# Graph-network kernel: gathered chunks moved to the front, their gathers written out, the second pass started on slabs that are still on chip

## The diff under test

The 12 gathered chunks are now the first (0 to 11), and chunks 12 to 67 are counted. The loop over the turns of gathers is gone: all 288 gathers of a pass are written out, each reads its row numbers where they lie, and the copies are gone. The first pass no longer stores its last four slabs. The second pass begins with these four (chunks 64 to 67), which are still on chip, and goes on with chunks 12 to 63; the loads of its first four slabs are gone. Its first two steps no longer wait for all seven blocks of the mean: the columns of a block are multiplied as soon as it is split. VectorE takes the first half of a block's split ahead of the next block's mean, and the second half behind it.

```diff
@@ gather_x, GpSimd
-                with pool.Fori(1, GTURNS + 1) as i:
-                    turn = turn_of(i, p)
+                for turn in range(GTURNS):
                     for k in range(GB):
 
-                        pool.wait_ge(gath.used, turn * GB + k + 1)
-                        pool.nop(nofuse=True)
-                        nc.gpsimd.tensor_copy(row_now[:, k * GT:(k + 1) * GT],
-                                              row_index[:, bass.ds((i - 1) * CT + k * GT, GT)]).then_inc(gath.index, 1)
-                        pool.wait_ge(gath.index, turn * GB + k + 1)
-                        pool.nop(nofuse=True)
+                        pool.wait_ge(gath.used, (p * GTURNS + turn) * GB + k + 1)
                         for t in range(k * GT, (k + 1) * GT):
+                            at = turn * CT + t
                             pool.indirect_dma_start(
                                 row_of(t), None, x3_tables[p],
-                                bass.IndirectOffsetOnAxis(ap=row_now[:, t:t + 1].bitcast(U32), axis=0),
+                                bass.IndirectOffsetOnAxis(ap=row_index[:, at:at + 1].bitcast(U32), axis=0),
                             ).then_inc(gath.rows[k], 16)
@@ stores and loads of the slabs
             def store_counts(c, k, i):
+                if isinstance(c, int) and c >= NCC - SLABS:
+                    return
...
-            for k in range(SLABS):
-
-                sp.wait_ge(slab_stored[k], 16 * (last_in(k) // SLABS + 2))
-                sp.wait_ge(count1.multiplied, last_in(k) + 1 + SLABS)
-                load_counts(k, k)
-
...
             def reload(c, k, i):
                 if is_first(c, SLABS):
+
+                    sp.wait_ge(slab_stored[k], 16 * (NCC // SLABS))
                     return
                 sp.wait_ge(count2.multiplied, c + 1)
-                load_counts(c, k)
+                load_counts(c - SLABS, k)
@@ TensorE between the passes and at the start of the second
-            pe.wait_ge(count1.done, 1)
-            for c in range(NC):
+            def turn_mean(c):
...
-            pe.wait_ge(split2.bottom, NC)
+            pe.wait_ge(count1.done, 1)
+            turn_mean(0)
+            turn_mean(1)
+            for c in range(NC):
+                if c + 2 < NC:
+                    turn_mean(c + 2)
+
+                pe.wait_ge(split2.bottom, c + 1)
+                for first in range(2):
+                    multiply(first, slabs[first], 4 + first, D, c * C, (c + 1) * C, count2.multiplied)
 
             def spread_chunk(c, k, i):
-                pe.wait_ge(slab_loaded[k], 16 * (i + 1))
-                pe.wait_ge(count2.collected, c + 1)
                 turn = turn_of(i, 1)
...
+                if not is_first(c, 2):
+                    if not is_first(c, SLABS):
+                        pe.wait_ge(slab_loaded[k], 16 * i)
+                    pe.wait_ge(count2.collected, c + 1)
+                    multiply(c, slabs[k], 4 + k % 2, D, 0, NT // 2, count2.multiplied)
+                    if turn is not None and k == GB:
+                        put_gathered(count2, turn, c + 1, D)
+                    multiply(c, slabs[k], 4 + k % 2, D, NT // 2, NT, count2.multiplied)
@@ VectorE between the passes
             mean_chunk(0)
             for c in range(NC):
+                rest_of_mean(c)
                 if c + 1 < NC:
                     mean_chunk(c + 1)
-                split_mean(c)
+                bottom_of_mean(c)
```

More of the change, by code:

```diff
@@ L63 @@
 NCC = NCH - GTURNS
-GT0 = NCC * CT
+GTILES = GTURNS * CT
 ROOM = 15616
@@ L69 @@
 assert NC * C == NT and (NG * GE - E) < GE and NW * W <= AW and N + WIN <= AW and NQ * QT <= NTILE
-assert (NCC - 1) // SLABS - 1 == GTURNS and GB < SLABS and CT % GT == 0 and WIN <= CW and GT0 < NREAL
+assert (NCC - 1) // SLABS - 1 == GTURNS and GB < SLABS and CT % GT == 0 and WIN <= CW and NTP - NREAL < CT
 assert N < FAR and HOTS * KW >= QT * 2 * KB and NQW * QW <= AW and CW <= P and CT % OLT == 0 and SPANS[0][1] <= BL
@@ L114, in bass_gnn @@
         key = sb("key", [P, NTP])
-        row_index = sb("row_index", [P, GTURNS * CT], I32)
-        row_now = sb("row_now", [P, CT], I32)
+        row_index = sb("row_index", [P, GTILES], I32)
         low_now = sb("low_now", [P, 2, CT], F16)
         key_now = sb("key_now", [P, 2, CT])
-        place_key = sb("place_key", [CW, NCH])
+        place_key = sb("place_key", [CW, SLABS + NCC])
         any_i = sb("any_i", [1, 1], I32)
         n_group_i = sb("n_group_i", [1, NQP], I32)
-        chunk_i = sb("chunk_i", [1, NCH], I32)
+        chunk_i = sb("chunk_i", [1, SLABS + NCC], I32)
+        gathered_i = sb("gathered_i", [1, GTURNS], I32)
         first = sb("first", [P, NG])
@@ L321, in __init__ @@
                 self.rows = [sem(f"{name}_rows{k}") for k in range(GB)]
-                self.index = sem(f"{name}_index")
                 self.hot = sem(f"{name}_hot")
@@ L449, in gathered_adds @@
             return (p + (i > 0)) * GTURNS + 1 if turn is None else turn + 1 + (k == GB)
-        def last_in(k):
-            return range(k, NCC, SLABS)[-1]
         def is_first(c, n=1):
@@ L1066, in _ @@
             nc.vector.memset(low[:, NQ * QT:NTP], 0.0)
-            nc.vector.memset(key[:, NQ * QT:NTP], -FAR)
-            nc.vector.memset(row_index[:, NTILE - GT0:], 0)
+            nc.vector.memset(key[:, NQ * QT:NTP], 0.0)
             nc.vector.memset(base[:, NQ:NQP], float(N))
@@ L1143, in _ @@
                                     ALU.mult)
-            nc.vector.tensor_copy(chunk_i[:, :], chunk_base[0:1, :])
+            nc.vector.tensor_copy(chunk_i[:, SLABS:], chunk_base[0:1, GTURNS:])
+            nc.vector.tensor_copy(chunk_i[:, 0:SLABS], chunk_base[0:1, NCH - SLABS:])
+            nc.vector.tensor_copy(gathered_i[:, :], chunk_base[0:1, 0:GTURNS])
             dve.wait_ge(s_src_turned, 1)
@@ L1153, in _ @@
             step(last)
-            nc.vector.tensor_copy(row_index[:, 0:NTILE - GT0], src_i[:, GT0:NTILE])
+            nc.vector.tensor_copy(row_index[:, :], src_i[:, 0:GTILES])
             step(nc.vector.tensor_scalar(low_i, src_i, P - 1, None, ALU.bitwise_and))
-            nc.vector.tensor_reduce(place_key[:, :], picked, AX_X, ALU.add)
+            nc.vector.tensor_reduce(place_key[:, SLABS:], picked[:, GTURNS:, :], AX_X, ALU.add)
+            nc.vector.tensor_reduce(place_key[:, 0:SLABS], picked[:, NCH - SLABS:, :], AX_X, ALU.add)
             step(nc.vector.tensor_tensor(src_less, src_i, low_i, ALU.subtract))
@@ L1173, in _ @@
             nc.vector.tensor_scalar(any_i[:, :], any_wide[0:1, :], 1.0, None, ALU.add)
-            counted_q = NCC * CP
+            gq = GTURNS * CP
             for t, (a, b) in enumerate(SPANS):
-                part = key_by[:, 0:counted_q, t]
+                part = key_by[:, gq:, t]
                 nc.vector.tensor_scalar(part, part, -float(a), float(NT), ALU.add, ALU.mult)
[L1179 to L1182, removed]
+            step(nc.vector.tensor_tensor(key_by[:, 0:gq, :], key_by[:, 0:gq, :],
+                                         rel[:, 0:gq].unsqueeze(2).to_broadcast([P, gq, QT]), ALU.add))
+            counted_tiles = slice(GTILES, NQ * QT)
+            step(nc.vector.tensor_tensor(key[:, counted_tiles], key[:, counted_tiles], high[:, counted_tiles], ALU.add))
             step(nc.vector.memset(acc[:, :], 0.0))
@@ L1190, in copy_keys @@
             def copy_keys(c, parity):
-                nc.vector.tensor_copy(low_now[:, parity, :], low[:, bass.ds(c * CT, CT)])
-                nc.vector.tensor_copy(key_now[:, parity, :], key[:, bass.ds(c * CT, CT)]).then_inc(key_copied, 1)
+                nc.vector.tensor_copy(low_now[:, parity, :], low[:, bass.ds(c * CT + GTILES, CT)])
+                nc.vector.tensor_copy(key_now[:, parity, :], key[:, bass.ds(c * CT + GTILES, CT)]).then_inc(key_copied, 1)
             def match_gathered(turn, i, k):
                 dve.wait_ge(gath.used, turn * GB + k + 1)
-                keys = key[:, bass.ds(GT0 + (i - 1) * CT + k * GT, GT)]
+                keys = key[:, bass.ds((i - 1) * CT + k * GT, GT)]
                 nc.vector.tensor_tensor(dst_hot[k], iota_lo[:, 0:WIN].unsqueeze(1).to_broadcast([P, GT, WIN]),
@@ L1212, in add_gathered @@
             def add_gathered(ps, turn, i, before, width):
-                at = dve.value_load(chunk_i[0:1, bass.ds(i + (NCC - 1), 1)], min_val=0, max_val=N)
+                at = dve.value_load(gathered_i[0:1, bass.ds(i - 1, 1)], min_val=0, max_val=N)
                 dve.wait_ge(gath.placed, turn + 2)
@@ L1217, in add_gathered, with collect @@
                 nc.vector.tensor_tensor(cols, cols, placed(width), ALU.add).then_inc(gath.added, 1)
-            def collect(ps, c, parity, width):
+            def collect(ps, c, parity, width, chunk):
                 bank = psum[0:CW, 4 + parity, :]
@@ L1223, in collect @@
                 dve.wait_ge(ps.placed, c + 1)
```

(24 more changed lines are left out.)

## The computation

```python
# 6250 nodes with 96 features, 206250 edges sorted by dst
def mean_agg(x):
    msg_sum = jax.ops.segment_sum(x[src], dst, num_segments=N)
    return msg_sum * inv_deg
neigh1 = mean_agg(h)            # first pass of the kernel
neigh2 = mean_agg(neigh1)       # second pass
x = _layernorm(x + 0.5 * neigh1 + 0.5 * neigh2)
...                             # then one gated message pass over all edges (third pass), an update and a second layernorm
edge_input = jnp.concatenate([x[src], edge_attr], axis=-1)
messages = _gelu(edge_input @ mW1 + mb1) @ mW2 + mb2
gates = jax.nn.sigmoid(_gelu(edge_input @ gW1 + gb1) @ gW2 + gb2)
aggregated = jax.ops.segment_sum(messages * gates, dst, num_segments=x.shape[0])
```

## Baseline

| what | value |
|---|---|
| time, median of 3 runs | 3444.41 us (3444.33 to 3445.94) |
| the profiled execution's own time | 3446.37 us |
| its span | 3444.6 us |
| TensorE (PE) busy | 2496.5 us (72%) |
| VectorE (DVE) busy | 2088.0 us (61%) |
| GpSimd (POOL) busy | 2302.8 us (67%) |
| the stretch 100 to 750 us (first pass): PE, DVE, POOL busy | 629.35, 623.95, 362.33 us |
| 750 to 800 us (between the passes): PE, DVE, POOL busy | 25.73, 31.85, 18.59 us |
| 800 to 1200 us (second pass): PE, DVE, POOL busy | 362.03, 117.78, 287.88 us |
| granted TensorE clock in these three stretches | 1.00, 0.68, 0.95 of full speed |
| data moved in these three stretches | 163, 241, 247 GB/s |

### Profiler output for the unedited kernel

How to read it: one execution, slowest core, us unless ns; L and a number is a source line. 1 busy time by engine, 2 the same in 40 slices (tenths; PEclk the granted TensorE clock), 3 DMA queues, 4 the chain that set the end, 5 groups by cost and what they waited for, 6 DMA issues and landing times. The chain is left out here.

```text
span 3444.6 us, 53751 instructions
## 1 busy us (share of the span) xinstructions
PE 2496.5 (72%) x15506; PEld 2117.3 (61%) x15507; DVE 2088.0 (61%) x4639; ACT 819.7 (24%) x1119; POOL 2302.8 (67%) x2335
## 2 busy tenths in 40 slices
PE   2999999997898865666666666666666666666665
PEld 1777777776776655655656566565665656656553
DVE  8999999985222235555555555555555555555557
ACT  2555555540000002212212122121221211212211
POOL 4766566406777705777777777777777777777765
PEclk9999999998999987777677776777767777677777
DMA  4644444747777733333333333333333333333321
GB/s 97 201 170 163 159 164 162 158 186 241 266 237 244 223 87 96 93 91 93 93 91 93 91 93 93 91 93 91 92 93 91 93 92 92 93 91 93 93 73 28
DMA packets 207990, 429.11 MB, mean 125 GB/s; under 512 B 76671, under 2 KB 158144, under 8 KB 193610
## 3 DMA queue, kind: packets, MB, share of 16 engines
q0 software_dynamic: 105024, 201.96, 24.2%
q1 hardware_dynamic: 102922, 226.60, 18.5%
HBM read 323.86 MB, written 104.52 MB: 124 GB/s over the span
## 5 line engine op out<-in xcount | busy, mean ns | idle before, releaser
L636 POOL DMA_INDIRECT room<-hidden_table,idx x1612 | 1527.6, 948 | 503.4 <-issue 490.8
L911 PE MATMUL psum<-w_edge_sb,ea_sb 128*128 128x192 f32 x3232 | 991.2, 493 | 524.6 <-DVE room L1552 523.0
L911 PEld LDWEIGHTS psum<-w_edge_sb,ea_sb 128*128 128x128 f32 x3232 | 915.5, 306 | 553.0 <-DVE room L1552 535.1
L720 PE MATMUL psum<-x,room 128*128 128x291 bf16 (+1 forms) x5488 | 769.9, 289 | 12.3 <-DVE x L1350 12.3
L1552 DVE TENSOR_TENSOR room<-room,psum 128x768 f32<-128x768 f32 x404 | 367.3, 950 | 658.3 <-DMA room<-hidden_table,idx 647.5
L1021 ACT ACTIVATE room<-room 128x768 f32<-128x768 f32 x404 | 340.6, 843 | 1401.9 <-DVE room L1552 1397.8
L599 POOL DMA_INDIRECT room<-x_table,row_now x480 | 542.4, 1130 | 187.7 <-issue 129.7
L720 PEld LDWEIGHTS psum<-x,room 128*128 128x128 f16 x5488 | 538.3, 98 | 174.2 <-DVE x L1350 12.6
L892 PE MATMUL psum<-room 128*97 128x64 f32 x3224 | 318.9, 252 | 206.2 <-DVE room L1573 206.2
L892 PEld LDWEIGHTS psum<-room 128*97 128x97 f32 x3224 | 295.5, 167 | 277.0 <-issue 214.2
L992 ACT CAST room<-psum 128x784 f16<-128x784 f32 x448 | 362.0, 812 | 354.5 <-PE psum L713 353.4
(11 more groups left out here) (176 smaller groups left out, 1297.5 us busy)
## 6 DMA issues: line engine op xcount, KB each, us to landing
counts<-room SPq DMA_DIRECT2D x56, 1568.0 KB, 5.5
room<-counts SPq DMA_DIRECT2D x56, 1568.0 KB
ea_sb<-in_ea SPq DMA_DIRECT2D x202, 128.0 KB
room<-hidden_table,idx POOLq DMA_INDIRECT x1612
room<-x_table,row_now POOLq DMA_INDIRECT x480
hidden_table<-room SPq DMA_DIRECT2D x7, 672.0 KB, 3.5
x_table<-x SPq DMA_DIRECT2D x1, 3601.5 KB, 23.4
x_table<-x SPq DMA_DIRECT2D x7, 514.5 KB, 5.4
```

The costliest lines, as they stand in the source:

```text
L636: pool.indirect_dma_start(hid[:, k, t, 0:D2], None, hidden_table, bass.IndirectOffsetOnAxis(ap=idx[:, k, t:t + 1].bitcast(U32), axis=0),). ...
L720: mm = nc.tensor.matmul(psum[0:CW, bank, 0:3 * width], slab[:, t * CW:(t + 1) * CW], x3[:, t, :, 0:width], start=(t == 0), stop=(t == NT - 1))
L911: mm = nc.tensor.matmul(pre_ps[h][:, t, :], ea_sb[:, k, h * P:h * P + P], w_edge_sb[:, t, :], start=True, stop=True)
```

## Measured

Run time went down by 1.2%.

The changed kernel took 3406.79 us, median of 4 runs (3399.39 to 3408.45), against 3445.18 us for the kernel before on the same chip. The ratio is 0.9883, with a 95% interval from 0.9866 to 0.9900: 38 to 40 us less. The profiled execution has a span of 3405.7 us, 38.9 us less than before.

A forecast was written before the change was run, and what follows sets the result against it. The prediction took GpSimd's gather stream to pace TensorE in the second pass; 24 us for copies plus 6 us for an earlier start made 30 us of 3444.4, so 3414 us, between 3396 and 3430 us.

The forecast's parts named there:

- 24 us for the copies: Second pass, GpSimd's stream: 0.66 us saved at each of 36 copies of row numbers, 24 us in all.
- Paced by the gathers: Second pass: TensorE waited 54.2 us for gathered rows, so what shortens GpSimd's stream shortens the pass.
- Nothing from the first pass: First pass: loses 36 copies too, but VectorE and TensorE are busy nearly throughout, GpSimd not; nothing counted.
- GpSimd starts 6 us earlier: Ahead of the second pass: VectorE's new order and dropped slab loads bring the table sooner; estimated 6 us.
- TensorE's own head start is worth little: Second pass's start: 98 matmuls of 15.17 us begun block by block gain little, as TensorE then waits for gathers earlier.
- The end keeps its shape: Second pass's end: last gather issued at 1204.25 us, used at 1226.28 us, last chunks behind it; shape unchanged.
- possible bonus: End of the second pass: 10 us more if gathers also land sooner there, not in the sum.
- Slower through written-out instructions: Second pass: instruction-fetch stalls of 0.15 us at 288 gathers cost 43 us, giving about 3457 us; chance of slower 0.05.

## Looking back

### Why the prediction was right in sign and range, and which steps failed

The kernel took 3406.8 us where 3414 us was predicted, in a range from 3396 to 3430 us. The sum was 24 us for the copies and 6 us for an earlier start; measured were 24 and nothing, and 18 us of another origin. That the total came so near is in part luck: 18 us that were not in the sum stood in place of the 6 us that did not come, and in the 24 us two terms of 5 us cancelled that it did not have either.

**The main cause.** In the second pass TensorE is paced by the rows that GpSimd gathers. Two things on that stream went away. First, the copies of row numbers ahead of each group of eight gathers: written out without copies, and nothing else changed, the kernel took 3422.8 us against 3449.6 us on the same chip, 27 us less. Second, a turn of gathers that was nearly all padding: with the padding merely reading different rows and nothing else changed, it took 3437.7 us, 12 us less. With both edits it took 3404.8 us, a ratio of 0.9874, and the whole change has 0.9883 with an interval from 0.9866 to 0.9900. Nothing else in the diff has to be called on, though a few us either way lie within these intervals.

**Paced by the gathers: held.** TensorE's waits for gathered rows went from 54.2 to 22.8 us as the stream of gathers became shorter.

**24 us for the copies: held, with luck in the exact size.** The prediction took 0.66 us from the gap across a copy, 36 times. In the trace the stream of issues of the second pass went from 400.7 to 377.0 us, 23.8 us less. Three pauses of 2.02 us in place of 0.30 us, which the loop made, are gone too, and that is 5.2 us more; the 288 issues themselves took 290.1 us in place of 284.9 us and used it up. With the gathers written out and nothing else changed the issues took 283.8 us and the stream 371.3 us, 29 us less than before.

**Nothing from the first pass: held.** There GpSimd has time to spare: with the copies gone it waited 119.8 us until TensorE had used its buffers, and the pass ended no sooner; TensorE began to turn the sums, which is the first step between the passes, at 770.3 us, 1.7 us later than before.

**GpSimd starts 6 us earlier: failed.** The prediction had VectorE hide a wait in each block of the mean, and the dropped loads of the slabs bring the table sooner. GpSimd started 2.3 us later, 1.7 us of it because the first pass ended later. VectorE's new order was to hide a wait of 0.82 us in each block, and it did, in all but the last; but the subtraction moved to where GpSimd adds the mean to x, and then it took 2.13 us in place of 0.85 us. Before, the second subtraction had met that addition, and lost only 0.5 us by it (1.36 us in place of 0.86). A block takes 4.15 us before and after. With GpSimd's additions left out the subtraction took 0.86 us, a block 2.88 us, and the first gather started at 799.1 us in place of 807.7 us. The Trainium skill states the rule in "SBUF — State Buffer", section "SBUF: two separate sides": a VectorE operation with two SBUF inputs and a GpSimd operation that reads SBUF take one pair of ports in turn, and whichever comes second waits for the whole of the other. The trace agrees: the addition ended at 794.86 us, 1.41 us after the subtraction had begun, and 1.41 + 0.86 is 2.27 us where 2.13 us was measured. Nor did dropping the loads of the slabs bring the table sooner: its last rows were there 6.3 us after the last block was split, before and after.

**TensorE's own head start is worth little: held.** It came to the third step of the second pass at 810.3 us in place of 814.8 us, and then waited for gathers all the same: 22.8 us in all, against 14.6 us in the kernel with the old start, the gathers written out and the padding spread. That kernel is as fast as the whole change.

**The end keeps its shape: failed, and this is the step that was mis-read.** The trace showed 20.2 us between the end of the last issue and the use of its rows. The prediction carried this delay over unchanged, without asking for its cause, and allowed 10 us as a possible bonus if rows landed sooner; no run shows that figure. The delay was a property of the data. The last gathered chunk held four tiles of edges and 20 of padding, whose row numbers were all 0. While these gathers drained, a packet took 0.40 us in the mean; with spread row numbers it took 0.11 us and the delay was 2.8 us. The code had it in plain sight, in the order of the chunks and in the row numbers set to 0, but the prediction gave the new order no effect. In the changed kernel the delay is 1.9 us: 18.3 us gained, and 2.7 us more behind it, as TensorE no longer stood still for 12.86 us and then ran at a granted clock of 0.50 (1.2 GHz). In the first pass the same slow turn cost nothing: TensorE waited for no gathered row there.

**Slower through written-out instructions: did not come.** In the second pass GpSimd's longest idle time ahead of a gather without another cause was 2.0 us with the loop and is 0.3 us with the gathers written out; no run shows the stall of 0.15 us a gather by which this was priced. The 5.2 us by which the issues took longer in the changed kernel are not the writing out, which by itself left them at 283.8 us.

What stays open: why gathers of one row drain four times slower. The runs show that the repeated row number does it, not what in the memory or the queues is behind it. Nor was the new start of the second pass tried by itself, and why the issues took longer in the changed kernel is not known.

### What to carry to other kernels

Look at the row numbers that padding is given: an indirect gather whose rows are all the same was not the cheapest one here but the dearest, and it belongs in no stretch that something waits for; spread it or skip it. When the rows of a stream's last piece come late, ask what is different about that piece before taking the delay as given. And before moving a VectorE operation into a gap, look at what GpSimd does in that gap.

### What the runs showed of the hardware

- In stretches where gathers with all 128 row numbers equal drained, a packet of 1.5 to 1.6 KB on the software queue took 0.40 to 0.47 us in the mean, against 0.10 to 0.11 us with different rows. While such gathers drained, 640 to 680 us in the first pass, the two queues together held 97% of the 16 engines' time.
- An indirect DMA of 128 rows was issued every 1.25 us (0.95 + 0.30 us, the usual case), in a loop or written out. In the loop three gathers of the second pass had 2.02 us of idle time ahead of them; written out, none had.
- A VectorE subtraction from two SBUF tiles went from 0.86 to 2.13 us beside a GpSimd addition of 2.15 us. The addition was held up as well: the first one between the passes, which began 0.73 us ahead of VectorE's subtraction, took 1.60 us, and the others, which began 0.16 us into another operation of VectorE on two SBUF tiles, took 2.15 us.
- After TensorE had been busy for 0.4 us of 13.2 us, in the kernel before, its granted clock was 0.50 (1.2 GHz) for the next 4.8 us of matmuls, to 1231 us; from 1233 us it was 1.00 (2.4 GHz).
